# Two products of each batch computed by GpSimd in place of VectorE

**Profile.** How to read it: one execution, slowest core, us unless ns; L and a number is a source line. 1 busy time by engine, 2 the same in 40 slices (tenths; PEclk the granted TensorE clock), 3 DMA queues, 4 the chain that set the end, 5 groups by cost and what they waited for, 6 DMA issues and landing times.

```text
span 1851.2 us, 45694 instructions
## 1 busy us (share of the span) xinstructions
PE 1763.5 (95%) x18943; PEld 926.3 (50%) x18945; DVE 1409.7 (76%) x4343; ACT 832.7 (45%) x987; POOL 371.7 (20%) x363
## 2 busy tenths in 40 slices
PE   6799999999999999999999999999999999999798
PEld 3344555455554545545445455544555445554454
DVE  8886698858988589875997759986698867988334
ACT  3466223762247431574216742277322762237521
POOL 6313110222112220122202212023120232112100
PEclk9899999999999999999999999999999999999999
DMA  7522540334302533216222164022540324402000
GB/s 200 140 73 49 125 104 13 90 76 117 78 28 75 123 78 81 69 29 160 57 58 78 21 159 99 17 78 55 126 103 13 84 64 118 95 14 67 8 1 23
DMA packets 71934, 140.96 MB, mean 76 GB/s; under 512 B 17392, under 2 KB 36592, under 8 KB 65776
## 3 DMA queue, kind: packets, MB, share of 16 engines
q1 hardware_dynamic: 71728, 138.06, 30.2%
HBM read 73.80 MB, written 57.41 MB: 71 GB/s over the span
## 4 chain that ended last, share of the span: by engine, by line
PE 69%; DVE 12%; ACT 7%; issue 6%; DMA 3%; POOL 2%; SPq 0%; POOLq 0%; DVEq 0%
PE psum L609 20%; PE psum L579 19%; PE psum L682 8%; PE psum L568 6%; PE psum L595 6%; ACT region L861 6%; PE psum L533 4%; DVE mx L1225 3%; PE psum L509 3%; DMA k_st<-scratch 2%; DVE mx L1221 2%; PE psum L776 2%; PE psum L498 2%; DVE dump L1229 1%; POOL rstd L976 1%
## 5 line engine op out<-in xcount | busy, mean ns | idle before, releaser
L861 ACT ACTIVATE region<-psum 128x1024 f32<-128x1024 f32 x576 | 555.6, 1027 | 243.4 <-PE psum L609 242.9
L1225 DVE TENSOR_REDUCE mx<-psum 128x1 f32<-128x512 f32 (+2 forms) x1120 | 573.9, 525 | 101.7 <-PE psum L609 93.9
L579 PE MATMUL psum<-region,w 128*128 128x512 f16 x2048 | 519.9, 378 | 0.0
L609 PE MATMUL psum<-k_st,q_st 96*32 96x512 bf16 (+11 forms) x3766 | 451.8, 331 | 30.4 <-DVE mx L1221 8.7
L854 ACT ACTIVATE region<-psum 128x512 f16<-128x512 f32 x256 | 152.9, 597 | 557.2 <-PE psum L579 445.0
L609 PE MATMUL psum<-q_st,k_st 99*32 99x512 bf16 (+4 forms) x5976 | 328.8, 327 | 20.0 <-ACT region L861 12.7
L682 PE MATMUL psum<-region,v_all 128*32 128x256 f32 (+3 forms) x4096 | 321.6, 406 | 5.6 <-issue 3.5
L985 POOL TENSOR_SCALAR_AFFINE_SELECT region<-region 128x512 f32<-128x512 f32 x256 | 170.2, 684 | 708.0 <-ACT region L861 707.0
L579 PEld LDWEIGHTS psum<-region,w 128*128 128x128 f16 x2048 | 195.2, 97 | 213.3
L609 PEld LDWEIGHTS psum<-k_st,q_st 96*32 96x32 bf16 (+3 forms) x3768 | 150.7, 96 | 255.5 <-DVE mx L1229 49.6
L1229 DVE CUSTOM_DVE_ANT_0 dump<-psum,tri_sb 128x128 bf16<-128x128 f32 x896 | 235.6, 281 | 0.0
(11 more groups left out here) (116 smaller groups left out, 1244.8 us busy)
## 6 DMA issues: line engine op xcount, KB each, us to landing
scratch<-parts SPq DMA_DIRECT2D x62, 384.0 KB, 4.4
q_st<-scratch SPq DMA_DIRECT2D x31, 768.0 KB, 7.2
k_st<-scratch SPq DMA_DIRECT2D x31, 768.0 KB, 8.4
scratch<-parts SPq DMA_DIRECT2D x62, 256.0 KB, 4.5
x_res<-in_x SPq DMA_DIRECT2D x8, 1024.0 KB, 9.8
out<-y SPq DMA_DIRECT2D x16, 512.0 KB, 2.9
scratch<-parts SPq DMA_DIRECT2D x62, 128.0 KB, 4.3
region<-in_xt SPq DMA_DIRECT2D x7, 1024.0 KB, 11.7
```

Source lines behind the costliest of these rows:

```text
L579: mm = pe.matmul(psum[:, q, :], w1[:, c, o * P:(o + 1) * P], a[:, c, :], start=(c == 0 and i == 0), stop=(c == 7 and i == 1), skip_group_c ...
L609: mm = pe.matmul(psum[i:i + columns[0], bank, col:col + n], weights[..., at + i:at + i + columns[0]], moving, start=start, stop=stop, skip ...
L861: act.activation(probs[:, U % RING, 2 * h:2 * h + 2, :], psum[:, 2 * h:2 * h + 2, :], ACT.Exp, scale=SCALE).then_inc(exp_done, 1)
L1225: op = dve.tensor_reduce(mx[:, g % 2, j, t, a // BANK:a // BANK + 1], psum[:, bank, col:col + wide], AX.X, ALU.max)
```

**Starting point.**

- median of 3 runs: 1852.45 us (1852.17 to 1854.24)
- the profiled execution: 1853.05 us, span 1851.2 us
- TensorE matmul (PE): 1763.5 us busy, 95%
- VectorE (DVE): 1409.7 us busy, 76%
- ScalarE (ACT): 832.7 us busy, 45%
- GpSimd (POOL): 371.7 us busy, 20%
- chain that ended last: PE 69%, DVE 12%, ACT 7%, issue 6%, DMA 3%, POOL 2%
- mean granted clock of TensorE: 0.991

**Task.**

```python
def reference(x, wq, wk, wv, wo, k0, k1, k2, s0, s1, s2):      # x: 8 x 1024 x 256 f32
    # causal attention, 16 heads of width 16
    q, k, v = rope(heads(x @ wq)), rope(heads(x @ wk)), heads(x @ wv)
    scores = where(causal, q @ k.T / sqrt(16), -inf)
    o = softmax(scores) @ v
    x = layernorm(x + merge(o) @ wo)
    # MLP with weights of +1 and -1
    h = concatenate([x, -x])
    h = relu(s0 * (h @ sign(k0))) * 2
    h = relu(s1 * (h @ sign(k1))) * 2
    return layernorm(x + s2 * (h @ sign(k2)))
```

**Patch.** The function `times_inverses` moves from VectorE's program to GpSimd's, with the same operands, waits and signal. VectorE ran the product of group 0 at unit 8 of group 1, and that of group 1 at unit 8 of group 2. GpSimd runs them behind the last mask (unit 5) of groups 1 and 2.

```diff
--- before.py
+++ after.py
@@ -113,7 +113,7 @@
 
 
 DIRECT = 2
-RECIP_UNIT, TIMES_UNIT = 3, 8
+RECIP_UNIT = 3
 
 
 def shares(total, weights):
@@ -1006,6 +1006,14 @@
                 pool.wait_ge(mid_done, n + 1)
                 less(parts[:, n % 2, 2, :], rest_of, parts[:, n % 2, 1, :]).then_inc(parts_done, 1)
 
+            def times_inverses(b, g):
+
+                pool.wait_ge(inv_in, (b * DIRECT + g + 1) * HG * 16)
+                pool.wait_ge(o_copied, b * 8 + 2 * g + 2)
+                if b + g:
+                    pool.wait_ge(packed, (b * DIRECT + g) * HG * 16)
+                pool.tensor_tensor(o_scaled[:, :], o_bufs[g % 2][:, :], recip_rows, ALU.mult).then_inc(normed, 1)
+
             def one(b, f, last=False):
                 for n in (2, 3):
                     if first(b):
@@ -1025,6 +1033,7 @@
                 masks(b, 0, MASKED[3:])
                 for g in range(1, G - 1):
                     masks(b, g)
+                    times_inverses(b, g - 1)
                 masks(b, G - 1, MASKED[:1])
                 if not last:
                     times_sin(b + 1, 0)
@@ -1280,14 +1289,6 @@
                     dve.wait_ge(inv_stored, (b * DIRECT + g) * 16)
                 dve.reciprocal(sums_inv[:, :], sums[:, :]).then_inc(recip_done, 1)
 
-            def times_inverses(b, g):
-
-                dve.wait_ge(inv_in, (b * DIRECT + g + 1) * HG * 16)
-                dve.wait_ge(o_copied, b * 8 + 2 * g + 2)
-                if b + g:
-                    dve.wait_ge(packed, (b * DIRECT + g) * HG * 16)
-                dve.tensor_tensor(o_scaled[:, :], o_bufs[g % 2][:, :], recip_rows, ALU.mult).then_inc(normed, 1)
-
             def attention(b, f, steps, last):
                 second_norm = norm2(f, 1) if f is not None else None
                 for g in range(G - 1):
@@ -1297,8 +1298,6 @@
                             take(second_norm, NORM_AT[u])
                         if u == RECIP_UNIT and g > 0:
                             invert_sums(b, g - 1)
-                        if u == TIMES_UNIT and g > 0:
-                            times_inverses(b, g - 1)
                         if g == G - 2 and u == SPLIT_UNIT + 1:
                             take(steps, 1)
 
```

**Predicted.** The prediction took TensorE to bound the kernel, busy for 95% of the span, with VectorE nearly as full mid-attention. 8 batches times 0.75 us gave 6 us off and a forecast of 1846.5 us, range 1843.5 to 1850.5 us.

**Outcome.** The kernel needs nearly the same time, 0.4% less.

The kernel takes 1846.86 us (median of 6 runs, 1842.74 to 1849.7) against 1852.33 us before (median of 6 runs, 1850.79 to 1864.83), a ratio of 0.996 with a 95% interval of 0.9943 to 0.9977. The profiled execution took 1845.76 us, span 1843.9 us, against 1853.05 us and 1851.2 us before.

What follows compares the result with a forecast made beforehand.

Steps and rivals of the forecast that it cites:

- the first product is on the path: Mid-attention, the chain of waits runs 1.14 us through VectorE's first product; TensorE then idles 0.58 us until the reduction ends.
- The size, 0.75 us per batch: TensorE's gain in the attention stage, taken between its visible hole (0.58 us) and the product's chain stretch (1.14 us).
- the gain lasts: ScalarE waits on TensorE at the same place in attention, so the time won there should last; no separate size.
- the second product brings nothing: Moving the second group's product gains nothing, because VectorE waits 3.42 us for TensorE soon after it.
- GpSimd has the room: GpSimd takes two products of about 2.4 us; the first ends by 1021.5, before the mask at 1027.34 us.
- The way to slower: GpSimd's product stops VectorE for its whole 2.4 us: 1.2 us lost per batch, about 1862 us; chance of slower 0.06.
- the sum: Over the attention stages of the whole kernel: 8 batches times 0.75 us, 6 us off.

**Why the prediction was right.**

**The main cause.** The kernel became 0.4% faster (0.9943 to 0.9977 of the time before; 1846.86 us against 1852.33 us) because the first group's product left VectorE at a place where VectorE was full. There VectorE reads maxima out of two banks, and TensorE may not write the next scores before a bank is read. The product's 1.22 us delayed the reductions behind it, and TensorE stood idle before its next scores, in what is called the hole here: it lost 0.81 us by it in each of seven batches and 0.48 us in the first, 6.2 us in sum. With the product gone, putting a spare reduction of 1.22 us on VectorE at the same place took the whole gain back: 1854.8 us against 1853.88 us for the kernel before. In that kernel the products and the transfers behind them were as early as in the kernel after, so that their being some 6 us earlier is worth nothing.

**That the first product is on the path.** The prediction read this from the chain of waits, which ran 1.14 us through the product, and from TensorE's idle time of 0.58 us behind it. With this product alone moved the kernel took 1845.83 us, 0.9961 of the time before (0.9949 to 0.9973): all of the gain.

**The size, 0.75 us per batch.** The prediction said that the reduction behind the product would end about 1.2 us sooner, and set what TensorE gains by it between the hole that the profile shows (0.58 us) and the product's stretch of the chain (1.14 us). The runs showed 0.81 us. Starts are a better measure than the idle time, since the ends of matmuls are modelled: the matmuls behind the hole started 1.19 us after the group before them, and 0.43 us once the product was gone. That is 0.76 us. It could be read before the change too: a pair of the same kinds of operations starts 0.43 us apart 3 us earlier. The other 0.05 us come about 1 us later, where two further groups started 0.75 us apart before and 0.70 us after. The 1.2 us of the reduction did not come: set against the copy of group 1's result in front of them (1024.62 us before, 1018.44 us after), the two reductions started 0.88 us and ended 0.82 us sooner. VectorE, now ahead, waits for TensorE itself, 0.18 us before these reductions. So the prediction had the reduction's gain too large and TensorE's about right. The 0.75 us was chosen between two bounds and not worked out, and that it came within 0.06 us is in part luck; so is the closeness of the forecast of 1846.5 us to the median of 1846.86 us, as single runs of this kernel differ by up to 7 us.

**That the gain lasts.** The prediction argued this from ScalarE, which waits for TensorE at the same place. Its wait behind the hole fell from 1.22 to 0.45 us, and from there to the end of a batch's attention the two kernels kept their distance within 0.03 us in six of eight batches.

**That the second product brings nothing.** The prediction argued that VectorE waits 3.42 us for TensorE soon after it. With the second product alone moved the ratio to the time before was 1.0 (0.9988 to 1.0013), and TensorE's hole of 0.58 us was still there; in the kernel after the wait has only grown, to 4.56 us:

```profile
1043.81 0.01 DVE L1074 LOAD_MASK_SELECT rope_buf<-psum  x1 [4.56 <-PE psum L533]
```

**That GpSimd has the room.** The estimate of 2.4 us came from its other product of 128x1024; it took 2.38 us, about 1.95 times VectorE's 1.22 us. The Trainium skill (GPSIMD Engine Reference, Elementwise — side-by-side cycle accounting) has 1.96 times for a two-input sum of 2048 f32 elements, and the trace agrees. The inverses were expected by 1019 us on the clock of the kernel before; the product began at 1012.24 us, which is 1018.4 us on that clock. GpSimd then idled 6.54 us before the next mask. With each product made twice on GpSimd the time was 1846.78 us, the same.

**The way to slower did not open, but it exists.** The prediction's fear was that GpSimd's product might stop VectorE. The reductions that run beside the product read PSUM and took 1.15 us for two of 128x512, with and without the product. By the Trainium skill (SBUF — State Buffer, the section on its two sides) GpSimd shares a pair of SBUF ports with those VectorE instructions that run in a two-port mode or read two SBUF inputs, and whoever comes second waits. The trace agrees as far as it goes: of VectorE's work beside the product, the reductions have one input from PSUM, and the masked maxima, with one input from PSUM and one from SBUF, took 0.28 us with and without it. A cast of 32x128 is another matter. Beside GpSimd's masks 0.56 us were taken by two of the 32 casts before and by three of the 32 after, against 0.21 or 0.22 us, and each of these ended 0.06 to 0.08 us after the masks. With each product made twice, such a cast that started beside a product took up to 1.04 us and ended 0.08 us after the product. So the prediction's mechanism is real for this cast; it cost nothing in the change because no cast falls beside a product there, and nothing with the products doubled because VectorE waits 3.73 us for TensorE soon after. No run shows in which mode the cast runs.

**What the sum left out.** The spans of the two profiled executions differ by 7.3 us, not by 6.2 us. The medians of six runs each differ by 5.5 us. Three things are mixed with the gain in the two profiles. At ScalarE's first copy of group 1's result, ahead of the first hole, the kernel after is already 2.84 us ahead (1.60 us of it by the first copy of group 0's). The change is not needed for that: with only the second product moved, which keeps every hole, the kernel was 3.23 us ahead there. From batch to batch, between the copies of group 0 and those of group 1, the distance shifts by up to 0.45 us either way, by what is not shown. And the last batch gave back 1.59 us. The first and the last piece go, the first only roughly, with TensorE's granted clock. Its mean over the first 120 us was 0.90 before and 0.94 after; it was 0.94 also in the two kernels with one product moved (2.10 and 3.23 us ahead), and 0.93 and 0.91 with the spare reduction and with the doubled products (0.87 and 1.21 us ahead). In the last batch TensorE waits 2.4 us for the rows of the maxima in both kernels, and then has the clock shown below, by stretches (PE, PEld, DVE, ACT, POOL busy and instructions, PEclk, DMA share, GB/s). Before:

```profile
1716.00:1718.40 2.40, 0.05 (x4) 0.06 (x8) 0.26 (x1) 0.96 (x2) 0.00 (x0) 1.00 0.13 21
1718.40:1720.00 1.60, 1.60 (x32) 0.76 (x32) 0.00 (x0) 0.99 (x2) 0.00 (x0) 1.00 0.65 113
```

After:

```profile
1707.20:1709.60 2.40, 0.03 (x4) 0.04 (x8) 0.00 (x0) 0.99 (x2) 0.00 (x0) 1.00 0.10 17
1709.60:1712.00 2.40, 2.40 (x28) 1.14 (x32) 0.00 (x0) 1.74 (x2) 0.00 (x0) 0.59 0.64 106
```

A granted clock of 0.59 is a stretch that is mostly at the lower level, 1.2 GHz. Two copies of ScalarE on either side of this place stood 6.29 us apart before and 7.88 us after. With only the first or only the second product moved they stood 7.85 and 7.37 us apart, with the spare reduction 7.39 us, and with each product made twice 7.72 us; in all four the clock was down to 0.50 in a stretch of 2 us. So the slow stretch comes with and without the change, and the one profile of the kernel before is the exception; why it has none, and whether the larger times of the three kernels with the gain mean anything, stays open.

**What to carry to other kernels.**

Read the worth of moving an operation off an engine from the starts of the bottleneck's instructions around it, not from the operation's length and not from the idle time shown: here 1.22 us of VectorE were worth 0.81 us by measurement, 0.76 us by the starts, and 0.58 us by the idle time in front of the matmuls. The same operation one group later, with VectorE waiting 3.42 us behind it, was worth nothing, although it looks the same in every table of busy time. An engine twice as slow was the right place for this work: GpSimd idled there for longer than the product takes, and what VectorE does beside it, reductions out of PSUM, ran on unhindered. Look at both: a product of GpSimd that had reached VectorE's cast held it until the product's end.

**What the runs showed of the hardware.**

- In the kernel after TensorE stood idle for 2.4 us in the last batch, and then ran at a mean granted clock of 0.59 for 2.4 us and 0.64 for the next 2.0 us. The same idle time in the kernel before was followed by a clock of 1.00. In the profiles of the four experiments, after idle times of 2.42 to 2.45 us at the same place, the clock was down to 0.50 in a stretch of 2 us.
- The time goes roughly with the mean granted clock of an execution: the fastest of six runs of the kernel after took 1842.74 us at 0.994, the slowest 1849.7 us at 0.990 (one at 0.989 took 1847.85 us). This spread is larger than the gain, while the gain of 0.81 us per batch repeats to 0.02 us in seven batches.
- Products of 2.38 us on GpSimd left VectorE's reductions out of PSUM at 1.15 us for two. A cast of 32x128 on VectorE, 0.21 us otherwise, took up to 1.04 us when it started beside such a product and 0.56 us beside two masks; each of these ended within 0.08 us of GpSimd's instruction.
